# Four graph layers as one program per engine, and three instead of two heads masked by GpSimd

## The diff under test

The four layers and the verdict become one block (`layers`): each engine runs the four stages one after the other in one program, without barriers between them. Tiles of successive stages lie at fixed places of one area. The row statistics are split in two portions (`Rows`): the first 120 graphs, and the 8 graphs of the last two chunks. Their steps are put into the programs of the layers before and behind. The square root and reciprocal become a logarithm, an exponential and one refinement on VectorE. The table that holds logarithm and exponential is loaded by name. In the four-head stage head 2 goes from TensorE's mask to GpSimd's, and its exponential goes ahead of the copy of `xt`. The diff, without its changes of indentation:

```diff
+class Programs:
+
+
+    def sync(self, f):
+        self.sp = f
+...
+class Plan:
+
+
+    def __init__(self, nc, base, runs):
+        self.nc, self.runs = nc, [[base + a, base + b] for a, b in runs]
+
+    def __call__(self, name, shape, dt):
+        size = math.prod(shape[1:]) * (2 if dt == BF16 else 4)
+        size = (size + 31) // 32 * 32
+        run = next(r for r in self.runs if r[1] - r[0] >= size)
+        run[0] += size
+        return self.nc.alloc_sbuf_tensor_at(name, shape, dt, offset=run[0] - size)
+class Rows:
+
+
+    def __init__(self, nc, sb, sem, L, stats, cut):
+        self.nc, self.stats, self.cut = nc, stats, cut
+        self.mean, self.rstd, self.nmr, self.d, self.v = (sb(f"{n}{L}", [N, B], F32) for n in ("mean", "rstd", "nmr", "dev", "var"))
+        self.link, self.var, self.log, self.root, self.done = (sem(f"rows{L}_{n}") for n in ("link", "var", "log", "root", "done"))
+
+    def columns(self, portion):
+        return slice(0, self.cut) if portion == 0 else slice(self.cut, B)
+
+    def variance(self, dve, portion):
+        nc, c = self.nc, self.columns(portion)
+        me, ve, mo, vo = (self.stats[:, c, n] for n in (1, 2, 4, 5))
+        mean, d, v = self.mean[:, c], self.d[:, c], self.v[:, c]
+        nc.vector.tensor_tensor(mean, me, mo, ALU.add).then_inc(self.link, 1)
+        nc.vector.tensor_tensor(d, me, mo, ALU.subtract).then_inc(self.link, 1)
+        nc.vector.tensor_tensor(v, ve, vo, ALU.add).then_inc(self.link, 1)
+        dve.wait_ge(self.link, 8 * portion + 3)
+        nc.vector.tensor_scalar(mean, mean, 0.5, None, ALU.mult)
+        nc.vector.scalar_tensor_tensor(d, d, 0.25, d, ALU.mult, ALU.mult).then_inc(self.link, 1)
+        nc.vector.tensor_scalar(v, v, 1.0 / D, EPS, ALU.mult, ALU.add).then_inc(self.link, 1)
+        dve.wait_ge(self.link, 8 * portion + 5)
+        nc.vector.tensor_tensor(v, v, d, ALU.add).then_inc(self.var, 1)
+
+    def roots(self, act, portion):
+
+        nc, c = self.nc, self.columns(portion)
+        act.wait_ge(self.var, portion + 1)
+        nc.scalar.activation(self.rstd[:, c], self.v[:, c], ACT.Ln).then_inc(self.log, 1)
+        act.wait_ge(self.log, portion + 1)
+        nc.scalar.activation(self.rstd[:, c], self.rstd[:, c], ACT.Exp, scale=-0.5).then_inc(self.root, 1)
+
+    def refine(self, dve, portion):
+
+        nc, c = self.nc, self.columns(portion)
+        r, d, v = self.rstd[:, c], self.d[:, c], self.v[:, c]
+        dve.wait_ge(self.root, portion + 1)
+        nc.vector.scalar_tensor_tensor(d, r, -0.5, r, ALU.mult, ALU.mult).then_inc(self.link, 1)
+        dve.wait_ge(self.link, 8 * portion + 6)
+        nc.vector.tensor_tensor(d, d, v, ALU.mult).then_inc(self.link, 1)
+        dve.wait_ge(self.link, 8 * portion + 7)
+        nc.vector.scalar_tensor_tensor(r, d, 1.5, r, ALU.add, ALU.mult).then_inc(self.link, 1)
+        dve.wait_ge(self.link, 8 * portion + 8)
+        nc.vector.scalar_tensor_tensor(self.nmr[:, c], self.mean[:, c], -1.0, r, ALU.mult, ALU.mult).then_inc(self.done, 1)
@@ multi: ScalarE @@
+        nc.scalar.preload_act_table_set("natural_log_exp_and_others")
         for n in range(3):
             copy_we(n, 0, n)
...
         evac_turned(T - 1, (T - 1) % RING, 0)
+        after.roots(act, 0)
         evac_turned(T - 1, (T - 1) % RING, 1)
@@ multi: VectorE @@
         steps(dve, step, end)
+        dve.wait_ge(s["stats"], T - 2)
+        after.variance(dve, 0)
         statistics(T - 2, (T - 2) % RING)
+        after.refine(dve, 0)
         invert(T - 1, (T - 1) % RING)
         statistics(T - 1, (T - 1) % RING)
+        dve.wait_ge(s["stats"], T)
+        after.variance(dve, 1)
...
-def row_statistics(nc, sb, sem, L, stats, mean, rstd, nmr=None):
-
-    s = {n: sem(f"st{L}_{n}") for n in ("var", "root", "link")}
-    d = sb(f"sd{L}", [N, B], F32)
-    v = sb(f"sv{L}", [N, B], F32)
-    me, ve, mo, vo = (stats[:, :, n] for n in (1, 2, 4, 5))
-    with nc.Block() as block:
-        @block.vector
-        def _(dve):
-            nc.vector.tensor_tensor(mean[:, :], me, mo, ALU.add).then_inc(s["link"], 1)
-            nc.vector.tensor_tensor(d[:, :], me, mo, ALU.subtract).then_inc(s["link"], 1)
-            nc.vector.tensor_tensor(v[:, :], ve, vo, ALU.add).then_inc(s["link"], 1)
-            dve.wait_ge(s["link"], 3)
-            nc.vector.tensor_scalar(mean[:, :], mean[:, :], 0.5, None, ALU.mult)
-            nc.vector.scalar_tensor_tensor(d[:, :], d[:, :], 0.25, d[:, :], ALU.mult, ALU.mult).then_inc(s["link"], 1)
-            nc.vector.tensor_scalar(v[:, :], v[:, :], 1.0 / D, EPS, ALU.mult, ALU.add).then_inc(s["link"], 1)
-            dve.wait_ge(s["link"], 5)
-            nc.vector.tensor_tensor(v[:, :], v[:, :], d[:, :], ALU.add).then_inc(s["var"], 1)
-            dve.wait_ge(s["root"], 1)
-            nc.vector.reciprocal(rstd[:, :], v[:, :]).then_inc(s["link"], 1)
-            if nmr is not None:
-                dve.wait_ge(s["link"], 6)
-                nc.vector.scalar_tensor_tensor(nmr[:, :], mean[:, :], -1.0, rstd[:, :], ALU.mult, ALU.mult)
-
-        @block.scalar
-        def _(act):
-            act.wait_ge(s["var"], 1)
-            nc.scalar.activation(v[:, :], v[:, :], ACT.Sqrt).then_inc(s["root"], 1)
@@ single: GpSimd, ScalarE, VectorE @@
+        pool.wait_ge(layer0.projected, 2 * T)
         for n in range(3):
             load_adj(n, n)
+        layer0.tail()
...
             if first == 0:
+                if known(n):
+                    act.wait_ge(before.done, 1 if n < T - 2 else 2)
                 need(act, s["y_out"], n - 5)
...
         row_exp(0, 0)
+        before.roots(act, 1)
         evac_xt(1, 1)
...
         elu(T - 1, (T - 1) % R8)
+        after.roots(act, 0)
...
         weights(0, 0, 0)
+        before.refine(dve, 1)
...
         steps(dve, step, end, R8)
+        dve.wait_ge(s["stats"], T - 2)
+        after.variance(dve, 0)
         elu(T - 1, (T - 1) % R8)
         statistics(T - 2, (T - 2) % R8)
+        after.refine(dve, 0)
+
+        def last():
             statistics(T - 1, (T - 1) % R8)
+            dve.wait_ge(s["stats"], T)
+            after.variance(dve, 1)
@@ relational: ScalarE, VectorE @@
         evac_xt(1, 1)
+        before.roots(act, 1)
         tanh(0, 0)
...
         steps(act, step, 26, R8)
+        nc.scalar.preload_act_table_set("natural_log_exp_and_others")
+        after.roots(act, 0)
...
-        for n in range(3):
-            normalize(n, n)
+        normalize(0, 0)
+        layer1.last()
+        normalize(1, 1)
+        normalize(2, 2)
         values(0, 0)
+        before.refine(dve, 1)
 
         def step(t, slot, lap):
+            if known(t) and t == T - 1:
+                dve.wait_ge(s["stats"], T - 2)
+                after.variance(dve, 0)
             if not known(t) or t >= 1:
                 finish(t - 1, (slot - 1) % R8)
...
         steps(dve, step, 26, R8)
+        after.refine(dve, 0)
+
+        def last():
             finish(T - 1, (T - 1) % R8)
             statistics(T - 1, (T - 1) % R8)
+            dve.wait_ge(s["stats"], T)
+            after.variance(dve, 1)
@@ heads: GpSimd, ScalarE, VectorE, TensorE @@
-        need(pool, s["pm"], 2 * (n - 3))
+            need(pool, s["pm"], 3 * (n - 3))
...
             mask(t, 0, slot)
             mask(t, 1, slot)
+            mask(t, 2, slot)
             biased(t, slot)
...
         evac_v(0, 0)
+        before.roots(act, 1)
...
             exps(t, 1, slot)
+            exps(t, 2, slot)
             if not known(t) or t + 2 < T:
                 evac_xt(t + 2, (slot + 2) % RING)
-            exps(t, 2, slot)
             exps(t, 3, slot)
...
         normalize(0, 0)
+        layer2.last()
         normalize(1, 1)
...
         normalize(2, 2)
+        before.refine(dve, 1)
...
-            need(pe, s["p"], H * (n - 1) + 2)
-            for h in range(2, H):
+            need(pe, s["p"], H * (n - 1) + 3)
+            for h in range(3, H):
                 need(pe, s["p"], H * (n - 1) + h + 1)
                 nc.tensor.matmul(S[h][:, :], far[:, :], nota[:, slot % 2, :], start=True, stop=False, skip_group_check=True)
...
-                    ins = nc.tensor.matmul(S[h][:, c], kt[r, slot % 2, c], qt[r, slot % 2, c], start=(h < 2), stop=(h < 2 or g == NG - 1),
+                    ins = nc.tensor.matmul(S[h][:, c], kt[r, slot % 2, c], qt[r, slot % 2, c], start=(h < 3), stop=(h < 3 or g == NG - 1),
...
-            need(pe, s["pm"], 2 * (n + 1))
+            need(pe, s["pm"], 3 * (n + 1))
...
         queries(0, 0)
+        pe.wait_ge(layer2.finished, T)
         keys(0, 0)
...
+def layers(nc, sb, sem, fast, pb, k, c, yres, stats, rall, rec1, adjbad, rsum, flag, out_ngd):
+
+    KB = 1024
+    base = (nc.sbuf_base + 31) // 32 * 32
+    fast.enter_context(nc.sbuf_tensor("area", [N, 104 * KB // 4], F32))
+    place0 = Plan(nc, base, [(0, 80 * KB)])
+    place1 = Plan(nc, base, [(0, 24 * KB), (80 * KB, 101 * KB)])
+    place2 = Plan(nc, base, [(24 * KB, 64 * KB)])
```

(23 more changed lines are left out.)

## The computation

```python
x = _layernorm(x + _L0_gnn_ref(x, adj, W, a))      # 8-head additive attention
x = _layernorm(x + _L1_gnn_ref(x, adj, W, a))      # 1-head additive attention, then elu
x = _layernorm(x + _L2_gnn_ref(x, nodemask, adj, ...))  # gated relational layer, then relu
x = _layernorm(x + _L3_gnn_ref(x, adj, Wq, Wk, Wv, Wo, bo))

# _L3_gnn_ref
scores = jnp.einsum('bhne,bhme->bhnm', Q, K) * scale
scores = jnp.where(mask, scores, -jnp.inf)
attn = jax.nn.softmax(scores, axis=-1)
heads = jnp.einsum('bhnm,bhme->bhne', attn, V)
return concat @ Wo.T + bo

# _layernorm
m = jnp.mean(x, axis=axis, keepdims=True)
v = jnp.var(x, axis=axis, keepdims=True)
return (x - m) / jnp.sqrt(v + eps)
```

## Where the time went without the edit

| | |
|---|---|
| time, median of 3 | 827.31 us (826.11 to 828.08) |
| profiled execution, its own time | 827.92 us |
| span of the profile | 822.1 us |
| TensorE busy (matmuls) | 700.0 us, 85% |
| VectorE busy | 616.0 us, 75% |
| ScalarE busy | 560.4 us, 68% |
| GpSimd busy | 399.7 us, 49% |
| granted TensorE clock, 570 to 800 us (four heads) | 1.00 |

### Its profile

How to read it: one execution, slowest core, us unless ns; L and a number is a source line. 1 busy time by engine, 2 the same in 40 slices (tenths; PEclk the granted TensorE clock), 3 DMA queues, 4 the chain that set the end, 5 groups by cost and what they waited for, 6 DMA issues and landing times. The chain is left out here.

```text
span 822.1 us, 26183 instructions
## 1 busy us (share of the span) xinstructions
PE 700.0 (85%) x8450; PEld 517.3 (63%) x8482; DVE 616.0 (75%) x1758; ACT 560.4 (68%) x1266; POOL 399.7 (49%) x615
## 2 busy tenths in 40 slices
PE   5589999999998728999964999959999999999982
PEld 3366666666666416676744999946666666666751
DVE  4158878888788727999984788874777787778765
ACT  1346666656665449999955999945777777877871
POOL 0447787787778422545431111103455545545540
PEclk9999999999999959999986999978999999999995
DMA  1514333333332011232311333310222222222211
GB/s 47 147 47 98 79 83 96 94 72 90 96 71 46 16 27 21 38 38 32 39 13 52 91 81 86 90 28 11 48 46 51 57 45 53 56 57 45 53 47 39
DMA packets 34919, 47.76 MB, mean 58 GB/s; under 512 B 4394, under 2 KB 18484, under 8 KB 34868
## 3 DMA queue, kind: packets, MB, share of 16 engines
q0 software_dynamic: 18576, 21.01, 16.1%
q1 hardware_dynamic: 16292, 26.10, 10.1%
HBM read 51.33 MB, written 8.39 MB: 73 GB/s over the span
## 5 line engine op out<-in xcount | busy, mean ns | idle before, releaser
L490 DVE SCALAR_TENSOR_TENSOR pp<-banks,floor,adj 128x1024 f32<-128x1024 f32 x128 | 157.3, 1249 | 2.9 <-PE banks L585 2.5
L1113 POOL TENSOR_TENSOR pp<-pp,adj 128x512 f32<-128x512 f32 x64 | 73.5, 1166 | 121.5 <-ACT pp L1154 121.5
L416 ACT COPY rows<-banks 128x640 bf16<-128x640 bf16 x64 | 44.3, 692 | 69.4 <-PE banks L562 69.2
L1154 ACT ACTIVATE pp<-banks,nobound 128x512 f32<-128x512 f32 x128 | 81.5, 696 | 3.8 <-PE banks L1336 2.1
L585 PE MATMUL banks<-pp,yv 128*17 128x128 f32 x2048 | 82.5, 280 | 1.5 <-DVE pp L490 1.4
L716 POOL TENSOR_TENSOR yres<-oo,x 128x512 f32 (+1 forms) x32 | 40.8, 1275 | 67.6 <-DVE oo L821 67.6
L572 PE MATMUL banks<-rows 32*128 32x128 bf16 x1024 | 51.5, 219 | 22.2 <-DVE pp L490 20.6
L1032 PE MATMUL banks<-w2b,xt 128*128 128x256 f32 x256 | 61.8, 385 | 0.0
L340 POOL TENSOR_TENSOR yv<-wh,yv 128x512 f32<-128x512 f32 x32 | 35.2, 1099 | 52.1 <-ACT yv L409 52.1
L916 POOL DMA_DIRECT2D adj<-in_adj x32 | 17.0, 533 | 85.1 <-ACT sq L951 74.1
L421 ACT COPY ot<-banks 128x512 f32<-128x512 f32 x64 | 37.4, 584 | 29.4 <-PE banks L585 29.4
(11 more groups left out here) (219 smaller groups left out, 1953.7 us busy)
## 6 DMA issues: line engine op xcount, KB each, us to landing
adj<-in_adjt POOLq DMA_DIRECT2D x96, 128.0 KB, 3.0
xt<-in_xt SPq DMA_DIRECT2D x32, 256.0 KB, 3.8
x<-in_x SPq DMA_DIRECT2D x32, 256.0 KB, 3.2
adj<-in_adj POOLq DMA_DIRECT2D x32, 256.0 KB, 3.0
out_ngd<-yres SPq DMA_DIRECT2D x32, 256.0 KB
w3q<-in_wq SPq DMA_DIRECT2D x1, 64.0 KB, 1.8
w3k<-in_wk SPq DMA_DIRECT2D x1, 64.0 KB, 2.2
ident<-in_ident SPq DMA_DIRECT2D x1, 64.0 KB
```

Source lines behind the costliest of these rows:

```text
L416: nc.scalar.copy(rows[:, slot % 2, a, :], R[:, 0:5 * N]).then_inc(s["rw"], 1)
L490: nc.vector.scalar_tensor_tensor(pp[:, g], S[g % 2][:, :].rearrange("p (h n) -> p h n", n=N), floor[:, slot:slot + 1], adj[:, slot, g:g + ...
L1113: nc.gpsimd.tensor_tensor(pp[:, slot % 2, h], pp[:, slot % 2, h], adj[:, slot], ALU.mult).then_inc(s["pm"], 1)
L1154: nc.scalar.activation(pp[:, slot % 2, h], S[h][:, :], ACT.Exp, bias=k["nobound"][:, :], scale=SCALE).then_inc(s["p"], 1)
```

## Expected

The prediction took TensorE's idle time at the joins and the four-head loop, turning from TensorE-bound to waiting for GpSimd, to decide: 827.3 - 20.5 (joins and end) + 11 (heads) = 817.8, predicted as 818 us, range 809 to 823.

## On the chip

The kernel now needs 1.6% less time.

The changed kernel took 812.44 us (811.85 to 814.14, 4 runs) where the kernel before took 826.71 us on the same chip: a ratio of 0.9835, 95% interval 0.9805 to 0.9865, 14.3 us less. The profiled span fell from 822.1 to 807.7 us, by 14.4.

A forecast was written before the change was run, and what follows sets the result against it.

The forecast's parts named there:

- The joins: Passages between layers: first transposes start 9.0 us earlier at the first join, 5.5 at the second, 2.8 at the third.
- Some 4 us of variance, root and refinement: At the joins: this work, estimated by the old timeline, still stands before the first normalization.
- The end: After the last layer: the verdict no longer waits 3.27 us for the last store.
- The heads: Four-head stage: the third GpSimd mask makes attend wait, 7.97 us a chunk from 7.62, 11 us over 31 chunks.
- the stretch from attend to the next chunk's first mask: Four-head loop: taken as 4.50 us, to which three masks of 3.41 us and 0.08 for the signal were added.
- the other case: Four-head loop: closes in about 7.8 us instead of 7.99 if the missing matmul brings the scores forward.

## Review

### Why the prediction was right

The kernel became 14.3 us faster, 1.65%, because TensorE's idle time at the three joins between the layers fell from 34.8 to 16.8 us and the wait of 3.3 us before the verdict went away; moving a third head's mask to GpSimd took 6.4 us of that back. With the mask back on TensorE and all else as changed, the kernel takes 0.973 of the time before instead of 0.9835. The forecast was 818 us in a range of 809 to 823; 812.44 us were measured.

**The joins.** The claim was that first transposes would come 9.0, 5.5 and 2.8 us earlier. TensorE's idle time in front of them fell by 9.0, 5.8 and 3.2 us. The method was to lay the new order over the durations of the old profile: which statistics can run under the last two chunks, and what still stands in a row behind them. Some 4 us of variance, root and refinement were to stand before the first normalization; at the first join of the changed kernel they take 4.24 us (286.12 to 290.36). The reason named was the right one but lumped two together. With the blocks merged and the statistics kept whole, the idle times were 10.0, 10.4 and 7.7 us: 6.7 us of idle time come from the barriers' absence and the new root, 11.3 us from the split, that is, from the statistics of 120 of 128 graphs being ready before the layer ends. Which share is larger in the time of the kernel stays open: the merging took it from 1.0073 of the time before (blocks, three masks) to 0.9911, the split from there to 0.9835.

**The end.** The claim was that the verdict loses its wait of 3.27 us for the barrier behind the last store. From the last attend to the verdict's start it is 3.35 us less (15.02 to 11.67).

**The heads.** The claim was that the third mask turns a loop bound by TensorE into one that waits for GpSimd, 7.97 instead of 7.62 us a chunk, 11 us in all. The mechanism was right and the size was off: the loop went from 7.565 to 7.771 us, 6.4 us in 31 chunks. Three things show the mechanism. In the changed kernel attend, the matmuls of the masked exponentials with the values, is released by the masks and starts 0.05 us behind them. With the third mask alone undone the loop is back at 7.565 us; with the third mask alone put into the kernel before the loop is 7.780 us and the kernel takes 1.0073. With half of the third mask's columns left out the loop falls to 7.383 us, below both. The exponential of head 2 moved with its mask in all of these, so the price is that of both together.

The term that was mis-sized is the stretch from attend to the next chunk's first mask. The prediction read 4.50 us from the old profile and shortened it by almost nothing, though it named the other case, about 7.8 us if the missing matmul brings the scores forward. In the changed kernel it is 4.28 us (673.48 to 677.76). One chunk of the kernel before, scores, reciprocals and first exponential:

```profile
698.99 1.17 PE L1336 MATMUL banks<-qt,kt 32*128 32x128 f32 x32
699.39 0.72 ACT L1164 ACTIVATE rec<-lden,excess 128x512 f32<-128x512 f32 x1
...
700.30 1.27 ACT L1154 ACTIVATE pp<-banks,nobound 128x512 f32<-128x512 f32 x2
```

Before, the scores ended at 700.16 us and the first exponential began at 700.30, 0.19 us behind ScalarE's reciprocals, so the scores were its release. Now they end at 676.84, the reciprocals at 677.00, and the exponential begins at 677.01: one mask matmul less moved the scores ahead until ScalarE's own chain took over as the release. The 7.62 us that the forecast started from was one chunk, longer than the stage's mean of 7.565; from the mean, its 7.97 us would have made 12.6 us instead of 11, so this slip hid a part of the other. The 4.6 us of the heads (11 less 6.4) are most of the 5.6 us between forecast and result; the joins and the end, 21.3 instead of 20.5 us, are most of the rest.

**The named table.** Before, the square root's table load stood beside VectorE's variance and cost the chain nothing, as the timeline of the kernel before shows: the load ends at 297.20, and ScalarE then still waits 0.68 us for VectorE.

```profile
295.92 1.28 ACT L673 ACT_TABLE_LOAD   x1 [6.51 <-PEq L1800]
...
297.89 0.31 ACT L673 ACTIVATE sv<-sv 128x128 f32<-128x128 f32 x1 [0.68 <-DVE sv L663]
```

At the first join the changed kernel has no load at all. That the new root itself gains or loses something was not tried apart from the merged programs. The Trainium skill, "ScalarE: Activation LUTs", section "Table sets: the hidden batching unit", says that logarithm and exponential share one table set; the missing load agrees with it.

So the change was worth its 14 us, and one part of it was a loss: without the third mask the same program runs in 0.973 of the time before.

### What to carry to other kernels

When an engine is full and a piece of its work goes to an idle one, write down the loop that the piece then lies in, from one start of the consumer to the next, and add its duration there: GpSimd was busy for 121.5 of 230 us in the four-head stage, 53%, and with one mask more it still closed the loop, 3.44 us of masks in a row. At a join between stages, ask first which part of the reduction between them can run before the last tiles are done; here that took 11.3 us off TensorE's idle time at the joins, and merging the blocks, with the new root, 6.7 us there and 3.35 us at the end. When a step leaves a chain, look for the second wait that ends almost as late: it caps the gain, as here, where the scores came 0.22 us earlier and the reciprocals then released the exponential 0.19 us earlier.

### What the runs showed of the hardware

VectorE's busy time rose by 44.2 us, 616.0 to 660.2, though it got few new instructions. The groups by line show where: two instructions of the four-head stage (count, busy us and mean ns of one, idle time before), first in the kernel before.

```profile
L1217 DVE TENSOR_SCALAR nota<-adj 128x512 bf16<-128x512 bf16 x32 | 9.0, 283 | 0.0
L1244 DVE TENSOR_TENSOR apart<-stats 128x4 f32 (+1 forms) x32 | 7.5, 235 | 4.5 <-DVE stats L1235 4.3
```

The same two in the changed kernel:

```profile
L1326 DVE TENSOR_SCALAR nota<-adj 128x512 bf16<-128x512 bf16 x32 | 33.3, 1041 | 0.0
L1353 DVE TENSOR_TENSOR apart<-stats 128x4 f32 (+1 forms) x32 | 28.7, 898 | 4.5 <-DVE stats L1344 4.3
```

24.3 and 21.2 us more, for the same data. Both now start while GpSimd is inside an instruction: `nota` begins at 677.98, 0.22 us behind the first mask, and lasts 1.09 us, about to the end of that mask; `apart` begins at 673.91 inside GpSimd's addition (673.39 to 674.66) and lasts 0.78 us, to its end. With the third mask undone they are back at 282 and 234 ns. Such busy time is waiting and not work: the instructions and their data are the same. The Trainium skill, "SBUF — State Buffer", section "Who interferes with whom", says that a VectorE instruction in a two-port mode, or with two inputs in SBUF against a GpSimd instruction that reads SBUF, waits for the whole GpSimd instruction if that one came first; these numbers agree. Here it lies off the chain that sets the loop: with half a third mask `nota` still took 1115 ns and the loop fell from 7.771 to 7.383 us.

TensorE's granted clock at the start of the four-head stage, behind the idle time of the join, differed from kernel to kernel. Its mean from the first transposes to the first attend, where 1.00 is the level of 2.4 GHz and 0.50 that of 1.2 GHz, was 0.64 before and 0.65 after the change, and that start took 15.3 and 15.7 us; in the four other kernels that were run (the mask moved alone, undone or halved, the statistics kept whole) it was 0.74 to 0.82, and the start took 12.7 to 13.7 us. With one profile for each kernel, 2 to 3 us between two spans can come from there; whether the edits or chance set the clock is not shown.
